# Reordering the setup ahead of a decoder's first attention, and the place of the cross-attention maxima among VectorE's steps

### Which function is being tuned?

```python
# first attention: one key and value for all heads, two null keys, normalised queries and keys
k, v = x @ Wkv                      # 64 columns each
q = layer_norm(x, gamma) @ Wq
q, k = l2norm(q) * q_scale, l2norm(k) * k_scale
attn = softmax(masked(q @ k.T * 8))
x = layernorm(x + (attn @ v) @ Wout)
# second (cross) attention: a bias from the boxes of the tokens
emb = [sin, cos](100 * pos * freq)  # log distances and log size ratios of all 256 x 256 pairs
g = relu(emb @ Wg + bg)             # per head
mn = softmax(log(clip(g, 1e-6)) + (x @ Wq + bq) @ (ctx @ Wk + bk).T / 8)
x = layernorm(x + (mn @ v) @ Wo + bo)
# feed-forward: 8 binary trees of 255 nodes, silu on the visited nodes only
x = layernorm(x + (silu(x @ W_in + b_in) * visited) @ W_out)
```

### What does the change do?

The weight wq is loaded as the fifth group, and the small inputs get semaphores of their own. ScalarE multiplies wq by gamma, in two pieces. VectorE computes the terms of both halves of the separable bias, ScalarE rounds all of them to bf16 and VectorE subtracts. GpSimd's share of that is gone. VectorE computes the norms of the queries between these steps, and the bias row (`relational_bias`) after the first maximum. The setup's buffers move to another place, so ScalarE's wait at the start of the first body goes. In the cross loop the maxima of pair s stand ahead of the products of pair s-1, and the next sequence's token statistics and tokens stand ahead of it, between the evictions of the box bias.

```diff
-        lr_f = kx[:, :, :].rearrange("p c s -> p (c s)")
+        early = x2[:, :, :].rearrange("p n d -> p (n d)")
+        lr_f = early[:, 2048:4096]
...
+            def load(semaphore, *pairs):
+                for dst, src in pairs:
+                    sp.dma_start(dst, src).then_inc(semaphore, 16)
+
+            load(s_x, (x_in, a["x"][0]))
+            load(s_gamma, (gamma, a["gamma"]), (ident[:], a["ident"]), (bg_r[:], a["bg"].partition_broadcast(SPLIT)))
+            load(s_wkv, (wkv[:], a["wkv"]))
+            load(s_xt, (x_t, a["x_t"][0]))
+            load(s_wq, (wq, a["wq"]))
+            load(s_lr_in, (lr_box, a["box_lr"]), (lr_k[:], a["lr_k"]), (lr_wg[:], a["lr_wg"]))
+            load(s_null_in, (nrow[:, 0:DH], a["null_k"]), (qs, a["q_scale"]), (ks, a["k_scale"]), (null_v, a["null_v"]))
+            load(s_box, (box_i, a["box_i"][0].partition_broadcast(JB)), (box_j[:], a["box_j"][0]))
+            load(s_const, (masks, a["masks"]), (head_sums[:], a["head_sums"]), (fconst[:], a["fconst"]),
+                 (bk, a["bk"]), (bv, a["bv"]), (bq, a["bq"]), (head_mask[:], a["head_mask"]),
+                 (key_mask[:], a["key_mask"]), (kron_w[:], a["kron_w"]))
+            load(s_ctx, (ctx_t, a["ctx_t"][0]))
+            load(s_xwk, (xwk[:], a["xwk"]))
+            load(s_wout, (wout, a["wout"]))
+            load(s_xwv, (xwv[:], a["xwv"]))
+            load(s_w2, (xwq[:], a["xwq"]), (xwo[:], a["xwo"]), (bo[:], a["bo"].partition_broadcast(P)))
 
...
@@ -664,21 +674,23 @@
             pe.wait_ge(s_wkv, 16)
             kv(-1)
             tokens_t(-1)
-            pe.wait_ge(s_nk, 1)
             for n in range(4):
+                pe.wait_ge(s_nk, min(n, 1) + 1)
                 queries(-1, n)
             keys_t(-1)
 
+            pe.wait_ge(s_nkeys, 1)
+            nc.tensor.transpose(psT[:, 0, 0:NULLS], nrow[:, :], ident[0:NULLS, 0:NULLS]).then_inc(s_set_pe, 1)
+            pe.wait_ge(s_const, 16 * LOADS_CONST)
+            query_norms(-1)
+            norms_t(-1)
             pe.wait_ge(s_wout, 16)
-            nc.tensor.transpose(psT[:, 0, 0:NULLS], nrow[:, :], ident[0:NULLS, 0:NULLS]).then_inc(s_set_pe, 1)
+            pe.wait_ge(s_nkeys, 2)
             for c in range(CH):
                 mm = nc.tensor.matmul(psT[0:H * NULLS, 1, 0:D], o_t[:, c, 0:H * NULLS], wout[:, c, :],
                                       start=(c == 0), stop=(c == CH - 1))
             mm.then_inc(s_set_pe, 1)
-            query_norms(-1)
-            norms_t(-1)
-            pe.wait_ge(s_w2, 16 * LOADS_W2)
-            pe.wait_ge(s_seq, 1)
+            pe.wait_ge(s_nkeys, 3)
             scores1(0, 0)
...
@@ -956,11 +968,22 @@
                     for half in range(2):
                         relational(n, half)
                 then(nc.vector.tensor_tensor(x1[:, :, :], x1[:, :, :], bo[:, :].unsqueeze(1).broadcast_to([P, NT, D]), ALU.add))
-                for n in (6, 7):
-                    for half in range(2):
-                        relational(n, half)
+                if not last:
+                    token_statistics(b, then)
+                for half in range(2):
+                    relational(6, half)
+                if not last:
+                    tokens(b)
+                for half in range(2):
+                    relational(7, half)
 
                 for s in range(STEPS):
+                    i = CH + s
+                    if s < CH:
+                        dve.wait_ge(s_sc, b * NPAIR + i + 1)
+                        four = psS[:, 2 * (i % 2):2 * (i % 2) + 2, :].rearrange("p h (t s) -> p t h s", t=NT)
+                        nc.vector.tensor_reduce(nmx[:, i, :].rearrange("p (t h) -> p t h", t=NT), four, AX.X, ALU.max,
+                                                negate=True).then_inc(s_bias, 1)
                     if 1 <= s <= CH:
                         i = CH + s - 1
                         dve.wait_ge(s_exp, b * 4 * NPAIR + 4 * (i + 1))
@@ -973,19 +996,9 @@
                                     psum_e[:, i, 2 * t + hh:2 * t + hh + 1]))
                         then(*steps)
                         nc.vector.reciprocal(rec[:, i, :], psum_e[:, i, :]).then_inc(s_rec, 1)
-                    i = CH + s
-                    if s < CH:
-                        dve.wait_ge(s_sc, b * NPAIR + i + 1)
-                        four = psS[:, 2 * (i % 2):2 * (i % 2) + 2, :].rearrange("p h (t s) -> p t h s", t=NT)
-                        nc.vector.tensor_reduce(nmx[:, i, :].rearrange("p (t h) -> p t h", t=NT), four, AX.X, ALU.max,
-                                                negate=True).then_inc(s_bias, 1)
                     if 2 <= s < CH + 2:
                         take_probs(CH + s - 2, 4 * P)
                     if not last:
-                        if s == 0:
-                            token_statistics(b, then)
-                        if s == 1:
-                            tokens(b)
                         if s == 4:
                             key_norms(b, then)
                         if s == 6:
...
-                                        null_v.unsqueeze(1).unsqueeze(1).broadcast_to([P, CH, H, NULLS]), ALU.mult)
+                                        null_v.unsqueeze(1).unsqueeze(1).broadcast_to([P, CH, H, NULLS]),
+                                        ALU.mult).then_inc(s_nkeys, 1)
                 nc.vector.tensor_tensor(kron[:, :, :], kron_w[:, :].unsqueeze(2).broadcast_to([P, H, JB // 2]),
                                         key_mask[:, :].unsqueeze(1).broadcast_to([P, H, JB // 2]), ALU.mult)
-                dve.wait_ge(s_wq, 16)
-                for k in range(KD):
-                    step = nc.vector.tensor_scalar(wq[:, k, :], wq[:, k, :], gamma[:, k:k + 1], None, ALU.mult)
-                step.then_inc(s_nk, 1)
 
             def separable_widths():
                 setup(nc.vector.tensor_tensor(lr_high, lr_high, lr_low, ALU.subtract))
...
                                                          trig.broadcast_to([P, r, H, JB]),
                                                          wg.broadcast_to([P, r, H, JB]), ALU.mult))
                 setup(*terms)
-                setup(nc.vector.tensor_tensor(lr_f[:, half], lr_f[:, half], lr_r[:, half], ALU.add))
-                split([lr_p[:, k, half] for k in range(SPLIT)], lr_f[:, half], lr_r[:, half]).then_inc(s_split, 1)
+                nc.vector.tensor_tensor(lr_f[:, lo:lo + 1024], lr_f[:, lo:lo + 1024], lr_r[:, lo:lo + 1024],
+                                        ALU.add).then_inc(s_terms, 1)
+
+            def separable_rest(half, k):
+
+                dve.wait_ge(s_parts, 2 * k + half + 1)
+                lo = half * 1024
+                x = (lr_f if k == 0 else lr_r)[:, lo:lo + 1024]
+                nc.vector.tensor_tensor(lr_r[:, lo:lo + 1024], x, lr_p[:, k, lo:lo + 1024], ALU.subtract).then_inc(s_terms, 1)
+
+            def separable_queries():
                 split([la_p[:, k, :] for k in range(SPLIT)], lr_turns[2][0:LR, :], lr_whole[2][0:LR, :]).then_inc(s_split, 1)
...
@@ -1091,31 +1109,42 @@
 
             then, links = chain(s_v, 0)
             token_statistics(-1, then)
-            dve.wait_ge(s_const, 16 * LOADS_CONST)
             dve.wait_ge(s_zero, 2)
             tokens(-1)
+            dve.wait_ge(s_gamma, 16 * 3)
+            key_norms(-1, then)
+            dve.wait_ge(s_lr_in, 16 * 3)
+            separable_widths()
+            keys(-1)
+            dve.wait_ge(s_null_in, 16 * 4)
+            geometry(-1, then)
+            separable_turns()
             null_keys()
-            separable_widths()
+            dve.wait_ge(s_const, 16 * LOADS_CONST)
             weights()
-            geometry(-1, then)
-            key_norms(-1, then)
-            keys(-1)
-            separable_turns()
-
             nc.vector.tensor_copy(identb[:, :], ident[:, :])
             nc.vector.tensor_copy(maskb[:, :, :], masks)
-
+            dve.wait_ge(s_lrs, 3)
+            separable_terms(0)
+            separable_terms(1)
+            query_sums(-1)
+            separable_rest(0, 0)
+            query_norms(-1)
+            dve.wait_ge(s_set_pe, 1)
+            nc.vector.tensor_scalar(kb[:, 0:NULLS], psT[:, 0, 0:NULLS], kqs, None, ALU.mult).then_inc(s_nkeys, 1)
+            separable_rest(1, 0)
+            distance_floor(-1, 0)
+            separable_rest(0, 1)
+            distance_floor(-1, 1)
+            separable_rest(1, 1)
+            distance_floor(-1, 2)
+            distance_floor(-1, 3)
+            separable_queries()
             setup(nc.vector.tensor_scalar(bq, bq, 1.0 / HEAD_SCALE, None, ALU.mult))
-            relational_bias()
-            separable_parts()
-            for n in range(PARTS):
-                distance_floor(-1, n)
-            query_sums(-1)
-            query_norms(-1)
             dve.wait_ge(s_set_pe, 2)
-            nc.vector.tensor_scalar(kb[:, 0:NULLS], psT[:, 0, 0:NULLS], kqs, None, ALU.mult)
```

(99 more changed lines are left out.)

### What does the profiler show before the change?

One profiled execution on the slowest core, in us unless ns is written; L12 is line 12 of the kernel. 1 busy time (PEld: TensorE's weight loads), 2 busy tenths in 40 slices (PEclk: granted clock), 3 DMA queues, 4 the chain that ended last, 5 costly groups with the idle time before them and its releaser, 6 DMA issues.

```text
span 1224.2 us, 19483 instructions
## 1 busy us (share of the span) xinstructions
PE 1118.8 (91%) x7089; PEld 780.5 (64%) x7105; DVE 830.8 (68%) x1980; ACT 636.2 (52%) x1535; POOL 365.7 (30%) x443
## 2 busy tenths in 40 slices
PE   3289999999999998999999999999998799999997
PEld 2156676767666666767676766666675566666665
DVE  4778768786887787688768886886886432434343
ACT  1464667476746755683767477646844322121211
POOL 0642345144414432361345045314522200000000
PEclk9689999999999999999999999999999999999999
DMA  7030100010001001000100010010012000000000
GB/s 262 9 92 10 39 10 1 10 40 9 1 10 48 1 5 45 10 1 10 39 10 2 10 48 1 1 38 2 1 69 75 2 0 1 18 1 18 1 18 18
DMA packets 14778, 30.05 MB, mean 25 GB/s; under 512 B 4763, under 2 KB 8603, under 8 KB 13083
## 3 DMA queue, kind: packets, MB, share of 16 engines
q1 hardware_dynamic: 14682, 28.80, 7.8%
HBM read 25.03 MB, written 3.77 MB: 24 GB/s over the span
## 4 chain that ended last, share of the span: by engine, by line
PE 69%; DVE 12%; POOL 8%; issue 7%; ACT 3%; SPq 1%; DMA 1%; another core or an unknown queue 0%; POOLq 0%; DVEq 0%; ACTq 0%
PE psO L363 9%; PE psO L514 8%; PE psT L496 8%; PE psS L712 7%; PE psO L737 7%; PE psO L530 6%; PE psS L610 5%; PE psO L523 5%; POOL q_r L1417 4%; PE psS L465 2%; PE psS L435 2%; POOL ee L1440 2%; DVE g L904 2%; POOL pn L1440 2%; ACT ee L1286 1%
## 5 line engine op out<-in xcount | busy, mean ns | idle before, releaser
L1440 POOL TENSOR_TENSOR ee<-ee,rec 128x512 f32<-128x512 f32 (+1 forms) x256 | 235.9, 932 | 156.8 <-DVE rec L975 156.8
L496 PE MATMUL psT<-ident,ee 128*128 128x128 f32 x896 | 120.6, 275 | 39.4 <-issue 26.4
L496 PEld LDWEIGHTS psT<-ident,ee 128*128 128x128 f32 x896 | 102.0, 141 | 77.3 <-issue 56.1
L1286 ACT ACTIVATE ee<-psS,sbias,q_r 128x130 f32<-128x130 f32 (+1 forms) x256 | 128.6, 525 | 20.9 <-DVE sbias L886 20.9
L1326 ACT ACTIVATE ee<-psS,nmx 128x256 f32<-128x256 f32 x256 | 100.6, 483 | 59.3 <-DVE nmx L980 58.7
L1396 ACT ACTIVATE g<-psS,inb 128x512 f32<-128x512 f32 x64 | 43.8, 687 | 168.5 <-DVE g L1136 156.9
L971 DVE CUSTOM_DVE_ANT_0 ee<-ee,g 128x256 f32<-128x256 f32 x256 | 93.7, 422 | 49.6 <-ACT ee L1326 49.6
L514 PE MATMUL psO<-pt,v 128*64 128x256 f32 (+1 forms) x1024 | 125.1, 365 | 0.0
L898 DVE COPY pt<-psT 128x512 f32<-128x512 f32 (+1 forms) x128 | 79.0, 617 | 65.9 <-PE psT L496 62.6
L712 PE MATMUL psS<-g,w_a 128*128 128x512 f32 x256 | 117.1, 601 | 0.8 <-ACT g L1386 0.8
L737 PE MATMUL psO<-w_b,g 128*128 128x256 f32 x512 | 115.6, 379 | 0.0
(11 more groups left out here) (185 smaller groups left out, 2175.4 us busy)
## 6 DMA issues: line engine op xcount, KB each, us to landing
w_b<-lr_d SPq DMA_DIRECT2D x24, 192.0 KB
inb<-in_x SPq DMA_DIRECT2D x8, 256.0 KB, 2.7
inb<-in_x_t SPq DMA_DIRECT2D x8, 256.0 KB, 2.7
inb<-in_box_i SPq DMA_DIRECT2D x8, 256.0 KB, 3.5
inb<-in_ctx_t SPq DMA_DIRECT2D x8, 256.0 KB, 2.9
w_a<-in_w_in SPq DMA_DIRECT2D x1, 2048.0 KB, 8.7
w_b<-in_w SPq DMA_DIRECT2D x1, 2048.0 KB, 8.4
out<-g SPq DMA_DIRECT2D x16, 128.0 KB, 1.8
```

The source lines that it names most:

```text
L496: mm = nc.tensor.transpose(psT[:, hh, lo:lo + P], src, ident[:, :])
L1286: nc.scalar.activation(ee[:, s % 3, t, hh, 0:n], psS[:, 2 * (s % 2) + hh, lo:lo + n], ACT.Exp, bias=sbias[:, s, j:j + 1], scale=q_r[:, t, ...
L1440: return nc.gpsimd.tensor_tensor(dst, ee[:, i % 3, t, :, lo:lo + n], rec[:, i, 2 * t:2 * t + 2].unsqueeze(2).broadcast_to([P, 2, n]), ALU. ...
```

### What were the times without the change?

| | before |
|---|---|
| median of 3 runs | 1224.42 us |
| the profiled execution, time and span | 1226.01 us, span 1224.2 us |
| busy, share of the span | PE 91%, DVE 68%, ACT 52%, POOL 30% |
| 0 to 71 us: PE busy, granted clock | 25.27 us, 0.81 |
| 71 to 905 us: PE busy, granted clock | 795.78 us, 1.00 |
| 905 to 1010 us: PE busy, granted clock | 92.32 us, 0.97 |
| 1010 to 1224 us: PE busy, granted clock | 205.39 us, 0.99 |
| cross maximum, 128x1024 (L980), one | 1197 ns |
| cross products, 128x256 (L971), one of four | 422 ns |

### Faster or slower?

The edit saved 3.3% of the run time.

The changed kernel takes 1183.88 us (median of four runs, 1182.82 to 1184.41) against 1224.5 us (median of four runs of the kernel before): a ratio of 0.9668, 95% interval 0.9651 to 0.9684, 40.6 us less.

What follows compares the result with a forecast made beforehand. The prediction took VectorE's list to bound the setup and a series cycle of exponentials, products and maxima to bound the cross loops' first steps. Gains of 21 + 17.5 + 5.5 = 44 us gave 1180.5 us, range 1170 to 1199 us.

Steps and rivals of the forecast that it cites:

- The setup: Before the first exponential: VectorE's list bounds it; table load moves from 70.9 us to near 49 us, 21 us gained.
- The weights should land near 12 us: Setup loads: the weights, now loaded fifth, land near 12 us instead of 18.7.
- VectorE's operations take 1.15 us once GpSimd is idle: Setup's separable terms: a 128x1024 subtraction takes VectorE 1.15 us with GpSimd idle, 3.02 us while GpSimd runs its half.
- The query power runs beside the rest: Setup: GpSimd's 5.44 us for the query norms runs beside the rest and off the path.
- The size: Setup: terms start near 26 us; ten times 1.15 us, floors' 4.6, about 6 of small work; table load near 49.
- The bias row behind the first maximum costs about 1 us: First attention: the bias row, moved behind the first maximum, costs about 1 us of the setup's gain.
- The cross loops: First steps of seven cross loops: maxima ahead of products break the 4.43 us cycle, 2.5 us each, 17.5 us.
- TensorE's unexplained waits: Cross loops, ahead of the transposes: 18.7 us over 6.6 bodies, 2.8 us a body, of which 2.5 us come back.
- the last body: Its cross loop, with no next sequence to project: steps go from 4.43 to about 3.5 us, six times, 5.5 us.
- the sentence on the other side: Cross loops: 64 steps each pass on the 1.2 us maximum, setup gain lost, end near 1245 us; slower: chance 0.02.
- The sum: Whole kernel: setup 21, seven cross loops 17.5 and last body 5.5 give 44 us, hence 1180.5 us.

### Why the prediction came near, and where it missed

**The main cause** of the 40.6 us is the setup: the first attention's exponentials begin at 46.1 us instead of 72.2 us. With the new setup alone the kernel took 1201.84 us, with the new cross part alone 1207.78 us, on a chip where the kernel before took 1225.2 us: 23.4 and 17.4 us, which add up to the whole. TensorE is busy 1118.8 and 1118.9 us in the two kernels; it is nearly full once the first attention runs, so 24.8 of the 26.1 us by which that starts earlier survive to the first cross loop, and nothing later takes them back.

**The setup was said to give 21 us and gave 24.8.** The steps named were the right ones in the main.
- "The weights should land near 12 us": ScalarE started on them at 10.55 us. With the load put back behind the small inputs the first exponential came 8.1 us later and the kernel took 1192.45 us, 0.9731 of the kernel before instead of 0.9668, which is 7.7 us more. This is the largest single share that a run isolates.
- "VectorE's operations take 1.15 us once GpSimd is idle": they took 1.21 us, one every 1.14 us. With one half given back to GpSimd they took 2.2 to 3.2 us, the first exponential came 6.9 us later and the time was 1190.81 us, 6.2 us more by the ratios. Not all of this is VectorE's: its maxima ended 5.4 us later (49.3 us), and the exponential then waited for the power, which stood behind GpSimd's half and ended at 51.3 us. The Trainium skill, page "SBUF — State Buffer", section "Who interferes with whom", says that a VectorE instruction with two SBUF inputs contends with a GpSimd instruction that reads SBUF. The same section of the Trainium skill calls the ports that the two engines share an exclusive lock. The turns seen here agree: 1.22 us for the operation that started first, 2.95 us for the next.
- "The query power runs beside the rest": it ran from 32.6 to 39.1 us and the maxima ended at 43.8 us. Before, it filled 65.07 to 70.51 us with nothing beside it that the exponential waited for. No run put this step back by itself, so its share of the rest (26.1 - 8.1 - 6.9 = 11.1 us, if the shares add) is read from the two timelines only.
- The size: the terms began at 23.8 us, not 26. The sines, which were to release them, ended at 22.3 us, and VectorE's own small work of the setup came last. One reason for the early sines stands in the timelines: the second group of query matmuls, ahead of them, took 1.97 us instead of 3.71 us. From the terms to the table load it took 21.0 us, not 23: the small work between the large operations is about 3 us, where 6 were allowed, and ScalarE's logarithms, not VectorE, ended last.
- "The bias row behind the first maximum costs about 1 us": from the first exponential to the first cross loop it takes 61.95 us instead of 60.67, 1.3 us. No run moved the row by itself.

**The cross loops were said to give 2.5 us in each of seven bodies, 17.5 us; they gave 2.05 us, 14.3 us.** The mechanism was right: with exponentials, products and maxima in series the exponentials followed each other every 4.43 us and TensorE waited in the loop's first steps; with the maxima ahead of the products that is gone. The term was too large because not all of TensorE's unexplained waits were this one. The prediction spread 18.7 us over 6.6 bodies, 2.8 us each; but the stretch from 100 to 800 us of the kernel before holds six cross loops, with four such waits in each, so it is 3.1 us a body. TensorE in one of these loops, before:

```profile
253.32 1.06 PE L496 MATMUL psT<-ident,ee 128*128 128x128 f32 x8 [0.67 <-issue]
...
257.40 1.06 PE L496 MATMUL psT<-ident,ee 128*128 128x128 f32 x8 [0.86 <-issue]
...
262.19 1.06 PE L496 MATMUL psT<-ident,ee 128*128 128x128 f32 x8 [1.06 <-issue]
...
287.96 1.06 PE L496 MATMUL psT<-ident,ee 128*128 128x128 f32 x8 [0.52 <-issue]
```

and in the changed kernel:

```profile
229.59 1.09 PE L498 MATMUL psT<-ident,ee 128*128 128x128 f32 x8 [0.41 <-POOL ee L1495]
...
259.05 1.06 PE L498 MATMUL psT<-ident,ee 128*128 128x128 f32 x8 [0.53 <-issue]
```

Only the first three, 2.6 us together, stand in the loop's first steps, where exponentials follow each other every 4.43 us. The fourth, at the loop's end, stays (0.53 us), and 0.41 us come back as a wait for GpSimd's division. Of the gain of a body, 1.66 us come with the order of the maxima and 0.41 us with the statistics and tokens moved out of the loop: with the latter left in it, the stretch from a cross loop's first exponential to the next body took 51.16 us, against 50.75 us in the changed kernel and 52.82 us before.

**The step that failed is the last body.** I gave it 5.5 us on the ground that VectorE's own work of 3.5 us a step would set its pace, six times 0.9 us less than 4.43. From the loop's first exponential to the transposes ahead of the trees it takes 44.8 us instead of 47.4: 2.6 us. The exponentials alone do come closer, eight of them within 26.4 us instead of 31.0, but that is not what ends the loop. What ends it are the transposes of the pairs. The sixth of them start 20.06 us behind the first, 4.0 us a pair, where before they took 22.15 us, 4.43 us a pair; what follows them takes 18.3 us in both kernels. That is 2.1 us, and 0.5 us more were gained ahead of the first transposes. VectorE does not set this pace, for in the changed kernel it is idle for 0.25 to 1.14 us ahead of each of the last four maxima, waiting for scores. The new order made a new ring: the products of a pair now wait for the maxima of the next pair, which wait for its scores, and these stand on TensorE behind transposes that wait for GpSimd two pairs back. The timeline of the last cross loop of the changed kernel shows one turn:

```profile
906.11 1.09 PE L498 MATMUL psT<-ident,ee 128*128 128x128 f32 x8 [1.37 <-POOL ee L1495]
...
907.13 1.08 PE L516 MATMUL psO<-pt,v 128*64 128x256 f32 x8
...
908.15 1.13 PE L620 MATMUL psS<-kx,q_t 64*128 64x256 f32 x8
...
909.33 1.23 DVE L985 TENSOR_REDUCE nmx<-psS 128x4 f32<-128x1024 f32 x1 [1.14 <-PE psS L620]
...
910.47 0.42 DVE L994 CUSTOM_DVE_ANT_0 ee<-ee,g 128x256 f32<-128x256 f32 x1
...
912.23 2.04 POOL L1495 TENSOR_TENSOR ee<-ee,rec 128x512 f32<-128x512 f32 x2 [2.51 <-DVE rec L998]
...
914.32 1.09 PE L498 MATMUL psT<-ident,ee 128*128 128x128 f32 x8 [1.37 <-POOL ee L1495]
```

The last row is the transposes that wait for this division: 914.32 - 906.11 = 8.21 us for two pairs, 4.1 us for one, against 4.43 us before. I had named this in the sentence on the other side, that products wait for the next pair's scores, but left it out of the sum. (The 1245 us given there do not follow from its terms: 64 steps times 1.2 us are 77 us. Nothing of this kind happened, as the loops of the other bodies got shorter.) Where TensorE has 4.9 us of work in a step, as in the later steps of the other bodies, the ring is hidden. A kernel that took the value products out of this ring ran in 1187.28 us and its exponentials came every 4.25 us, for its own ring through ScalarE's copies was longer (1.01 + 1.11 + 1.07 + 1.06 us). VectorE did not set the pace there either (it was idle 0.38 us ahead of each maximum), but what the loop would take without a ring is not shown.

The last body's remaining 0.8 us (3.4 - 2.6) and the 0.9 us given back at the trees are TensorE's clock, and no run ties them to the change. The transposes ahead of the trees and the trees' first matmuls, before:

```profile
974.36 1.97 PE L697 MATMUL psT<-ident,x 128*128 128x128 f32 x8 [3.66 <-DVE x L782]
977.11 5.64 PE L712 MATMUL psS<-g,w_a 128*128 128x512 f32 x8 [0.78 <-ACT g L1386]
```

and in the changed kernel:

```profile
932.64 1.09 PE L709 MATMUL psT<-ident,x 128*128 128x128 f32 x8 [3.66 <-DVE x L794]
934.62 6.56 PE L724 MATMUL psS<-g,w_a 128*128 128x512 f32 x8 [0.89 <-ACT g L1441]
```

TensorE had been idle for 3.66 us in both. Before, the granted clock was 0.50, the level of 1.2 GHz, over the transposes and the first of the matmuls (974.3 to 980.9 us); after the change it was still 0.92 over the transposes (932.6 to 933.8 us) and 0.50 from 933.8 to 940.4 us. So the transposes got faster and the matmuls slower; from the start of the one to the end of the other it is 8.4 us before and 8.5 us after. In two kernels that differ from the changed one in the setup alone the transposes took 1.97 us and the eight matmuls 5.18 us in the one and 6.74 us in the other. So the place at which the clock falls and rises differs by more than the 0.9 us between kernels whose last body and trees are the same.

**The sum** was 44 us and the spans differ by 41.6 us, since the errors were of opposite sign: 3.8 us too little in the setup, 3.2 us too much in the seven loops and 3.0 us too much in the last body with the trees. That the time came within 3.4 us of 1180.5 us is in part this luck; the range of 1170 to 1199 us would have held without it.

### What carries over to other kernels?

Where the longest engine is nearly full from some point on, the time ahead of that point is the whole prize: list what its first work truly needs, load that first, and let everything else run beside it. When an operation moves ahead of another in an engine's list, follow the new order round all engines, with the pairs in flight; the old ring goes but a new one comes, and its length over the pairs it spans can set the pace wherever the busiest engine has spare time, as it did in the last body here. Half the work given to a second engine can be no gain if both engines then take turns, and what stands behind that work on the second engine comes later.

### What did the hardware show that I had not expected?

- VectorE and GpSimd took turns at 128x1024 operations: 2.95 us for VectorE's instead of 1.22. But GpSimd's power on 128x32, from 32.59 to 39.07 us, did not hold up VectorE's operations with two SBUF inputs: in the changed kernel four of them ran inside it at 1.21 to 1.28 us. It was itself slower there, 6.48 us, than in the setup before, 5.44 us, where VectorE had little to do beside it; no run shows why. The rule in the section "Who interferes with whom" of the Trainium skill's page "SBUF — State Buffer", two SBUF inputs against a GpSimd instruction that reads SBUF, covers this pair too; here VectorE's operations did not wait, and the measurement decides.
- In the loop it happens as well. With the products right behind the maxima they meet GpSimd's division more often: one such product took 1.08 us while the division (2.04 us from 223.84 us) ran, where one takes 0.42 us alone, and the products' mean rose from 422 to 468 ns. In VectorE's timeline of the changed kernel:

```profile
225.07 1.08 DVE L994 CUSTOM_DVE_ANT_0 ee<-ee,g 128x256 f32<-128x256 f32 x1
...
226.43 0.42 DVE L994 CUSTOM_DVE_ANT_0 ee<-ee,g 128x256 f32<-128x256 f32 x1
```
- The second group of query matmuls took 3.71 us before and 1.97 us after, and the first 3.78 us in both, while the granted clock reads 1.00 for all of these stretches (20 to 30 us before, 11 to 24 us after). In the kernel that loads the weights behind the small inputs the second group, from 24.3 us on, took 3.75 us again. Why the early groups run at half pace is not shown by these records.
